# One transformer block with log-sparse attention: score slot of zeros written once, ScalarE measures four entering groups, half-width base matmuls, new instruction orders

**Trace summary.** The page is one execution under the profiler, slowest core; times in us unless marked ns, Lnnn a source line. Parts: engine busy times, 40 slices in busy tenths (PEclk is TensorE's granted clock), DMA queues, the critical chain, the costliest instruction groups (busy, mean ns, idle before and its releaser), DMA issues.

```text
span 226.3 us, 3606 instructions
## 1 busy us (share of the span) xinstructions
PE 184.1 (81%) x1108; PEld 93.4 (41%) x1108; DVE 180.6 (80%) x451; ACT 111.6 (49%) x311; POOL 161.8 (72%) x197
## 2 busy tenths in 40 slices
PE   7688985739090998778999999499997799999961
PEld 2223523212020643532645634364464366364840
DVE  5869999999999959999569986760598679866562
ACT  2354755410010035595589468315982725655980
POOL 7342228776799959999999999489297997835031
PEclk9969999985769569999999999758999999999997
DMA  6920000599897899983944399798586710100002
GB/s 183 263 66 0 0 3 1 146 212 216 197 217 197 209 233 225 232 183 107 219 104 127 86 224 234 218 227 209 130 198 142 158 33 0 49 1 23 26 24 69
DMA packets 18388, 30.51 MB, mean 135 GB/s; under 512 B 2753, under 2 KB 15042, under 8 KB 16322
## 3 DMA queue, kind: packets, MB, share of 16 engines
q10 hardware_dynamic: 4176, 22.22, 43.3%
q1 hardware_dynamic: 14194, 8.07, 13.3%
HBM read 25.17 MB, written 5.11 MB: 134 GB/s over the span
## 4 chain that ended last, share of the span: by engine, by line
PE 30%; POOL 28%; DVE 16%; DMA 10%; issue 9%; ACT 3%; ACTq 1%; SPq 1%; POOLq 1%; DVEq 0%
POOL ws L662 15%; DMA packed<-wt 8%; DVE qk L869 5%; PE xbank L1187 5%; PE xbank L1178 5%; PE xbank L1168 4%; POOL wt L601 3%; PE xbank L1163 3%; POOL wt L612 3%; DVE qk L875 3%; DVE ws L930 2%; DMA x_all<-x 2%; PE q_bank L1178 2%; PE q_bank L1187 2%; PE v_bank L1178 2%
## 5 line engine op out<-in xcount | busy, mean ns | idle before, releaser
L662 POOL TENSOR_TENSOR ws<-ws 128x1024 f32<-128x1024 f32 (+1 forms) x36 | 76.2, 2117 | 8.0 <-DVE ws L930 7.4
L930 DVE TENSOR_TENSOR ws<-v_bank,ws 128x896 f32<-128x896 f32 (+4 forms) x54 | 48.0, 905 | 3.8 <-DMA ws<-packed 3.8
L1137 PE MATMUL scores<-qk,head_sum 128*32 128x512 f32 (+1 forms) x256 | 28.0, 573 | 6.6 <-DVE es_raw L897 6.3
L1187 PE MATMUL xbank<-hid,wproj 128*128 128x512 f32 (+1 forms) x56 | 26.8, 577 | 1.2 <-ACT hid L799 1.2
L869 DVE SCALAR_TENSOR_TENSOR qk<-q_bank,bias_cols,kT 128x512 f32<-128x512 f32 (+9 forms) x40 | 24.8, 688 | 2.0 <-ACT kT L722 1.9
L1178 PE MATMUL xbank<-xnT_ff,wfc 128*128 128x512 f32 (+1 forms) x48 | 24.3, 598 | 1.8 <-ACT xnT_ff L713 1.2
L875 DVE SCALAR_TENSOR_TENSOR qk<-q_bank,bias_cols,kT 128x1024 f32<-128x1024 f32 x20 | 24.3, 1266 | 0.3 <-issue 0.2
L1168 PE MATMUL xbank<-wo,ws 128*64 128x128 f32 x264 | 23.9, 319 | 0.0
L1163 PE MATMUL xbank<-wo_base,ws_base 17*128 17x128 f32 x52 | 14.9, 373 | 9.9 <-POOL ws L662 6.7
L799 ACT ACTIVATE hid<-hid 128x512 f32<-128x512 f32 (+1 forms) x36 | 20.7, 581 | 1.6 <-POOL ws L662 1.1
L793 ACT ACTIVATE hid<-xbank 128x512 f32<-128x512 f32 (+1 forms) x24 | 13.4, 559 | 12.6 <-PE xbank L1178 8.0
(11 more groups left out here) (146 smaller groups left out, 345.9 us busy)
## 6 DMA issues: line engine op xcount, KB each, us to landing
ws<-packed ACTq DMA_DIRECT2D x16, 1024.0 KB, 7.6
ws<-packed ACTq DMA_DIRECT2D x4, 768.0 KB, 10.7
packed<-wt SPq DMA_DIRECT2D x16, 128.0 KB
ws<-packed ACTq DMA_DIRECT2D x4, 512.0 KB, 5.8
x_all<-x SPq DMA_DIRECT2D x7, 256.0 KB, 5.3
out<-x_all SPq DMA_DIRECT2D x7, 256.0 KB, 2.3
packed<-wt SPq DMA_DIRECT2D x4, 96.0 KB
x_all<-x SPq DMA_DIRECT2D x2, 128.0 KB, 3.3
```

Of the source, the lines that this page charges most:

```text
L662: e.tensor_tensor(out=a, in0=a, in1=b, op=ALU.add).then_inc(merged, 1)
L930: return v.tensor_tensor(out=w, in0=steps_of(tokens, o - o2, slots, [CH, i1 - i0], [1, CH]), in1=w, op=ALU.mult)
L1137: last = t.matmul(scores[32 * j:32 * j + 32, k, :], head_sum[:, half, :], qk[:, u % 2, k, tok:tok + CH], start=half == 0, stop=half == 1)
L1187: last = t.matmul(bank[:, 0:n], wproj[:, f, :], hid[:, g % 2, f, 0:n], start=f == 0, stop=f == FB - 1)
```

**Timings so far.**

| what | value |
|---|---|
| median of 3 runs | 229.02 us (228.38 to 229.28) |
| the profiled execution's own time, its span | 228.11 us, 226.3 us |
| busy: PE, DVE, POOL, ACT | 184.1, 180.6, 161.8, 111.6 us |
| mean granted PE clock, as a share of 2.4 GHz | 0.91 |
| moved by DMA | 30.51 MB, of which spreads 22.22 MB |
| a spread; a pack | 512 to 1024 KB; 64 to 128 KB |

**Reference program.**

```python
x = x + layernorm(attention(layernorm(x)))
x = x + layernorm(spiking_ffn(layernorm(x)))

# attention: 16 heads of 8 numbers, scale sqrt(8)
raw    = einsum('blhd,bmhd->bhlm', q, k)
scores = where(mask, raw, 0.0) / scale      # masked scores are 0, not -inf
out    = einsum('bhlm,bmhd->blhd', softmax(scores), v) @ Wo.T + bo
# mask[i, j]: j == i or j == i - 2**n

# feed forward: 512 hidden
y = square(relu(x @ W_fc.T)) @ W_proj.T     # then five steps of a leaky neuron:
mem = 0.9 * mem + y - (mem > 1);  spikes += mem > 1;  result: spikes / 5
```

**Patch.** Five things are edited.
- The zero slot goes to the front, as slot 0 of the scores in PSUM. DVE writes it once; PE computes only the 10 (even halves) or 11 others. Even halves read 11 slots, odd halves 12 (`in_scores`). The exponents, the sums and the differences move by one slot.
- ACT measures entering groups 3, 4, 5 and 6 (`powers_in`): row sums by four Identity activations with accumulation, the negative mean, then four Square activations with accumulation. POOL then makes no mean for these.
- The base matmul of a block is made in two halves of 64 columns, for the lower and upper 64 tokens.
- Other homes: marks on DVE for groups 2 and 3 in place of 4, 5 and 6; the four squares of group 8 on POOL in place of ACT. The warm-up is 28 matmuls of 256 columns in place of 14 of 512. A stage `keep` exists but is listed nowhere.
- All five order tables are new. Loads: Wo ahead of the feed-forward weights. The tables' lines are left out below but for a few; three places show what they do.

```diff
 ON_DVE = {
-    "marks": (4, 5, 6),
+    "in": (0, 1, 2, 7, 8),
+    "marks": (2, 3),
     "mid": (5, 6, 7, 8),
     "ff": (2, 3, 4, 5, 6, 7, 8),
     "out": (3, 4, 5, 6, 7, 8),
     "relu": (),
 }
-ON_POOL = {"square": (), "sum": (0, 1, 2, 3)}
-ON_PE = {"shift": ()}
+ON_POOL = {"square": (8,), "sum": (0, 1, 2, 3)}
 FOLD = ()
-WARM = 14
+KEEP = ()
+WARM, KEEPS = 28, 8
...
-    ("load x", 0), ("load ffn", 0), ("load x", 1), ("load wo", 0), ("load x", 2), ("load x", 3),
+    ("load x", 0), ("load wo", 0), ("load x", 1), ("load ffn", 0), ("load x", 2), ("load x", 3),
...
-    ("turned in", 2), ("norm in", 3), ("keys", 1), ("turned in", 3), ("norm in", 4), ("norm in", 5),
+    ("norm in", 0), ("turned in", 0), ("norm in", 1), ("turned in", 1), ("keys", 0),
+    ("powers in", 3), ("norm in", 2), ("powers in", 4), ("turned in", 2), ("norm in", 3),
+    ("keys", 1), ("exp", 0), ("turned in", 3), ("norm in", 4), ("total", 0), ("keys", 2),
...
-    ("down 1", 8), ("down 2", 8), ("down 3", 8), ("count", 8, 3),
+    ("down", 8, 2), ("down 1", 8), ("down 2", 8), ("count", 7, 3), ("down 3", 8), ("count", 8, 4),
...
+        warm_x = sb("warm_x", [P, 2 * P], BF16)
...
-        qk = sb("qk", [P, 2, SLOTS, HALF])
+        qk = sb("qk", [P, 2, NK, HALF])
...
-        neg_ident = sb("neg_ident", [P, P])
...
+        row_sums = sb("row_sums", [P, G_IN, NB])
...
+        def in_scores(u):
+
+            return NK + u % 2
...
         def measured(n, g):
-            if n == "in":
-                return ln_mom[n], g + 1
             return (ln_mom if g in ON_DVE[n] else ln_power)[n], count_to(n, g, g in ON_DVE[n])
...
-                if n != "in" and g not in ON_DVE[n]:
+                if g not in ON_DVE[n]:
...
+                if g not in ON_DVE["in"]:
+                    return
...
-                                in1=es[:, h, SLOTS, :].unsqueeze(1).to_broadcast([P, n, CH]),
+                                in1=es[:, h, 0, :].unsqueeze(1).to_broadcast([P, n, CH]),
...
-                e.tensor_tensor(out=s_part[:, 0:6, :], in0=es[:, h, 0:6, :], in1=es[:, h, 6:12, :], op=ALU.add)\
+                e.tensor_tensor(out=s_part[:, 0:6, :], in0=es[:, h, 1:7, :], in1=es[:, h, 7:13, :], op=ALU.add)\
...
             def exponent(u):
 
                 h = u % 2
-                act.wait_ge(*shift_made(u))
+                act.wait_ge(shifted, u + 1)
                 if u >= 2:
                     act.wait_ge(wt_ready, CHUNKS * (u - 1))
-                raw = scores[:, 0:SLOTS, :] if u in ON_PE["shift"] else es_raw[:, :, :]
-                s.activation(es[:, h, 1:1 + SLOTS, :], raw, ACT.Exp, scale=SCALE)\
-                    .then_inc(exp_ready, 1)
+                n = in_scores(u)
+                s.activation(es[:, h, 0:n, :], es_raw[:, 0:n, :], ACT.Exp, scale=SCALE).then_inc(exp_ready, 1)
                 act.wait_ge(exp_ready, u + 1)
-                s.activation(es[:, h, 0, :], es[:, h, SLOTS, :], ACT.Identity, scale=float(L - NK))\
+                s.activation(es[:, h, SLOTS, :], es[:, h, 0, :], ACT.Identity, scale=float(L + 1 - n))\
                     .then_inc(all_base, 1)
...
+            def powers_in(g):
+                u, first, n = IN_GROUPS[g]
+                done = upto(ON_DVE["in"], g, False)
+                act.wait_ge(x_in[g], 16)
+                if done > 1:
+                    act.wait_ge(ln_power["in"], done - 1)
+                for i in range(n):
+                    last = s.activation(squares["in"][:, i, :], rows(IN_GROUPS[g])[:, i, :], ACT.Identity,
+                                        accum_out=row_sums[:, g, i:i + 1])
+                last.then_inc(sums_by_act, 1)
+                act.wait_ge(sums_by_act, done)
+                s.activation(neg_mean[:, u, first:first + n], row_sums[:, g, 0:n], ACT.Identity,
+                             scale=-1.0 / (D * float(np.sqrt(D)))).then_inc(mean_by_act, 1)
+                act.wait_ge(mean_by_act, done)
+                for i in range(n):
+                    last = s.activation(squares["in"][:, i, :], rows(IN_GROUPS[g])[:, i, :], ACT.Square,
+                                        scale=1.0 / float(np.sqrt(D)), bias=neg_mean[:, u, first + i:first + i + 1],
+                                        accum_out=power["in"][:, g, i:i + 1])
+                last.then_inc(ln_power["in"], 1)
+
...
-                act.wait_ge(mean_ready, entered(u))
+                act.wait_ge(mean_ready, upto(ON_DVE["in"], entered(u) - 1))
+                act.wait_ge(mean_by_act, upto(ON_DVE["in"], entered(u) - 1, False))
...
             def maximum(u):
                 dve.wait_ge(scores_ready, 2 * u + 2)
                 if u >= 1:
-                    dve.wait_ge(*shift_made(u - 1))
-                v.tensor_reduce(s_max[:, :], scores[:, 0:SLOTS, :].rearrange("p k t -> p t k"), AX.X,
+                    dve.wait_ge(shifted, u)
+                v.tensor_reduce(s_max[:, :], scores[:, 0:in_scores(u), :].rearrange("p k t -> p t k"), AX.X,
                                 ALU.max).then_inc(max_ready, 1)
 
             def shift_scores(u):
                 dve.wait_ge(max_ready, u + 1)
                 if u >= 1:
                     dve.wait_ge(exp_ready, u)
-                v.tensor_tensor(out=es_raw[:, :, :], in0=scores[:, 0:SLOTS, :],
-                                in1=s_max[:, :].unsqueeze(1).to_broadcast([P, SLOTS, CH]),
+                n = in_scores(u)
+                v.tensor_tensor(out=es_raw[:, 0:n, :], in0=scores[:, 0:n, :],
+                                in1=s_max[:, :].unsqueeze(1).to_broadcast([P, n, CH]),
                                 op=ALU.subtract).then_inc(shifted, 1)
...
-                v.tensor_reduce(s_sum[:, :], es[:, h, 0:SLOTS, :].rearrange("p k t -> p t k"), AX.X, ALU.add)\
+                v.tensor_reduce(s_sum[:, :], es[:, h, 1:SLOTS + 1, :].rearrange("p k t -> p t k"), AX.X, ALU.add)\
...
-                v.memset(qk[:, 1, BASE, :], 0.0)
-                v.memset(qk[:, 0, FAR:SLOTS, :], 0.0).then_inc(dve_set, 1)
+                v.memset(es[:, 0, SLOTS - 1, :], 0.0)
+                v.memset(scores[:, 0, :], 0.0).then_inc(dve_set, 1)
                 dve.wait_ge(pool_set, 4)
-                v.tensor_copy(center_bf[:, :], center[:, :])
-                v.tensor_scalar(neg_ident[:, :], ident[:, :], -1.0, None, ALU.mult).then_inc(dve_set, 1)
+                v.tensor_copy(center_bf[:, :], center[:, :]).then_inc(dve_set, 1)
 
...
-                    pe.wait_ge(*scores_read(u - 1))
-                k = slice(0, 8) if g == 0 else slice(8, SLOTS)
+                    pe.wait_ge(shifted, u)
+                k = range(0, 7) if g == 0 else range(7, in_scores(u) - 1)
+                to, k = slice(k.start + 1, k.stop + 1), slice(k.start, k.stop)
                 for half in range(2):
                     for j in range(4):
                         tok = (2 * j + half) * CH
-                        last = t.matmul(scores[32 * j:32 * j + 32, k, :], head_sum[:, half, :],
+                        last = t.matmul(scores[32 * j:32 * j + 32, to, :], head_sum[:, half, :],
                                         qk[:, u % 2, k, tok:tok + CH], start=half == 0, stop=half == 1)
                 last.then_inc(scores_ready, 1)
...
-                    t.matmul(bank[:, cols], ws_base[:, h, (first + i) * P:(first + i + 1) * P],
-                             wo_base[:, u // 2 % 2, :], start=True, stop=False)
+                    for half in range(2):
+                        tok = (first + i) * P + CH * half
+                        t.matmul(bank[CH * half:CH * half + CH, cols], ws_base[:, h, tok:tok + CH],
+                                 wo_base[:, u // 2 % 2, :], start=True, stop=False)
...
-                    last = t.matmul(bank[:, :], warm_x[:, 0:P], warm_x[:, :], start=True, stop=True)
+                    last = t.matmul(bank[:, 0:2 * P], warm_x[:, 0:P], warm_x[:, :], start=True, stop=True)
```

240 lines of the change are left out of this document (121 added, 119 removed), and 33 rows, old and new, of tables (ACT_ORDER, PE_ORDER).

**Predicted.** Bound by a chain over all engines: late first attention, some 120 us of POOL and PE work, fixed tail. Last attention ends at 185.5, plus tail 25.2 gives 210.7, plus 1.8 around the span 212.5; forecast 213 us, range 204 to 224.

**Outcome.** New time over old: 0.954, so faster.

The changed kernel takes 219.54 us (median of 4 runs, 216.39 to 221.21) against 228.8 (4 runs, 228.38 to 229.28); the ratio is 0.954, 95% interval 0.948 to 0.960. Run once more beside other kernels it took 220.06 against 227.95, ratio 0.964 (0.959 to 0.968). So it is 8 to 9 us faster; 16 were forecast. The time lies within the range, the sign is right, and 6.5 us are missing. (Ratios leave out runs more than 1.5% above the fastest of their kernel, and medians keep them; where a kernel's runs lie far apart, a ratio rests on few of them.)

What follows compares the result with a forecast made beforehand.

Steps and rivals of the forecast that it cites:

- Start: Up to the first attention: half 0 goes first on every engine, so it starts at 60.6 instead of 73.69.
- exponents start at 24.0, 1.4 after they could: Half 0's exponents on ACT: held 1.4 by measuring two entering groups, starting at 24.0 against 31.05 before.
- POOL's work: POOL from first attention to last merge: 113.4 us of work plus 10 (4 to 18) idle, ending at 184.0.
- PE's work: PE from first to last attention: 114.7 us of work plus 10 idle, ending at 185.3.
- The one at 145 should not [be cold], 4 blocks, 3 us less: PE's attention at 145, before at the 1.2 GHz level, runs at full clock: 3 us less work.
- The base: Half-width base matmuls on PE: four take 0.30 instead of 0.41, 0.11 less per block, 3.6 us over 32 blocks.
- The scores: PE behind the first attention: half 4's scores add 2.79; fewer columns save 0.35 per half, 1.4 over four.
- Tail: After the last attention: 23.65 us plus 1.5 (0 to 4) for ACT's added marks, 25.2.
- A: Rival, the middle: transfers are the limit and longer queues take back all but 6 us of lead; 223 us, chance 0.14.
- B: Rival: waits nearly vanish, POOL idles 4 and the tail stays 23.65; 206 us, chance 0.09.
- C: Rival, ACT's queue: a norm waiting for group 8's root holds spreads, some 7.5 us per stall; 236 us, chance 0.07.
- D: Rival: base halves run one after the other (13 us), POOL's squares hold the last group (2 to 3); 229, chance 0.04.

Runs made afterwards that it cites:

- measure_dve: The changed kernel with entering groups 3 to 6 measured on DVE again instead of ACT: 219.78 us.
- keep_01: The changed kernel plus small matmuls of zeros on PE, 10 ahead of the first attention and 20 ahead of the second: 216.81 us, ratio 0.950.
- root8: The changed kernel with the root of entering group 8 on POOL ahead of group 0's second merge instead of behind its last: 222.14 us, ratio 0.965.
- square_act: The changed kernel with the last group's four squares on ACT again instead of POOL: 220.5 us, ratio 0.965.

**Why the prediction was right, and where its size was wrong.**

**Start: right.** First attention 61.2 for 60.6. The step "exponents start at 24.0, 1.4 after they could" was off: they followed the shift at once (23.08), since ACT measured a group in 3.2 us and not 3.5, and its copy of the keys was done at 11.96 and not 12.9. By measure_dve the gain of 12.5 us there is not the measuring's. That 61.2 is so near to 60.6 is in part luck: traces that start alike reach it up to 2.7 later. (The first spread, worked out as 33.3, should read 33.0 by its own terms, 30.2 + 2.78; it left at 33.05.)

**POOL's work: right; its idle time, mis-sized.** 113.9 for 113.4. Idle was 14.2 where I took 10 (4 to 18). The 10 had no sum behind it. 4.4 of the 14.2 is the one wait at 104, which keep_01 brings down to 1.6, and there, where the clock holds, the idle is 9.5.

**PE's work: the step that failed.** 121.8 for 114.7, with its idle as told (9.9 for 10). Three terms. "The one at 145 should not [be cold], 4 blocks, 3 us less": the clock did hold at 145, but fell at 82, and the granted clock over the whole stretch is 0.92 as before; these 3 us never came. The base: 0.05 a block and not 0.11; by lines its matmuls are 15.9 in all instead of 17.8 before, 1.9 saved for 3.6, so 1.7 are missing. The scores: 13.1 in the stretch instead of 9.9, 3.2 more where +2.8 and -1.4 were reckoned, 1.8 missing. Nearly all of it is half 4: I reckoned 2.79 - 0.35 for it, the price at full clock, but it stands right behind the first attention, which I had called cold, and took 4.11. (Half 5 ran slow in both kernels: 3.91 before, 2.58 + 1.07 now.) Together 6.5 of the 7.1.

**From last merge to last attention: mis-sized.** 3.6 us for 1.6. Before it was 3.64 as well (199.01 to 202.65); PE stands behind work of other groups then, and I should have kept the row. With 0.6 from the start, 0.5 of POOL's work and 4.2 of its idle this makes the 7.3 by which the last attention (192.9) missed 185.6.

**Tail: right in its size, by an allowance.** 25.2 for 25.2. But the 1.5 had no sum behind it, and ACT was busy 15.4, not some 17. Some 0.5 of the 1.5 goes with PE's clock in the tail, 0.87 for 0.93 before: in keep_01, with the same ACT work and 0.92, the tail is 24.7.

**Rivals.** A: the DMA share stayed at 0.69 and the longest wait of ACT for a pack was 2.1, so the transfers did not take the lead back. But they didn't leave the chain of work that ended last. The third packs of halves 5 and 7 (96 KB each) stand on it from issue to landing, and then a spread; in keep_01 they do as well (7.56, 8.98 and 6.36). The chain's DMA rows from 100 to 200 us (start, duration), in the changed kernel and then before:

```profile
123.53 7.63 DMA packed<-wt
161.93 8.94 DMA packed<-wt
170.94 6.35 DMA ws<-packed
```

```profile
130.72 13.54 DMA packed<-wt
170.47 4.88 DMA packed<-wt
```

So of 18.4 us for packs 16.6 are left, where the prediction counted on the stall of the earlier trace rows to go. No run here shortens them; what that would be worth stays open. B: no. C: its wait was there to the letter (8.9 us, group 8's root after half 0's last merge at 61), and cost nothing, by root8. D: the base's four matmuls take 0.36 and not 0.82, and POOL's squares cost the tail nothing that square_act shows. What took back part of the lead, a clock that falls at another place, I had priced, but only as a loss that goes away. The moved marks, the loads and the warm-up were not tested alone.

**What to carry to other kernels.**

When a change takes PE's work forward past the end of a wait, the wait does not vanish from PE: ask where PE will now stand idle, and price the stretch behind that gap at the lower clock, with everything queued behind it. If a gap of a few us ahead of dense work can't be closed, small matmuls of zeros in it can be cheaper than the gap: 30 of them gave 3.2 us here. And an engine's wait, however long in the list of waits, is a cost only if what stands behind it isn't held by something else too.

**What was not expected of the hardware.**

One kernel's runs differ by 2% (216.4 to 221.2 over ten runs of the changed one, 226.4 to 231.6 over the 50 of the kernel before beside these experiments), and in the changed one time goes with the mean granted clock. Identical instructions in identical order are granted different clocks: square_act edits nothing before the tail, and in its trace PE stands idle for only 0.26 ahead of the second attention and is granted 1.00 from 80 to 90, where the two profiled runs of the changed kernel were granted 0.67 and 0.82 from 80 to 85 and 0.50 from 85 to 90. There the clock fell in the middle of the first attention, the scores behind it ended 0.9 later, and the next gap was gone. So a fall at one place may shift the next (argued from this one trace), and an edit of 1 us can't be read from the time of one run.

A second thing: small matmuls of zeros held the clock at both gaps in which they were put. In keep_01 it is 1.00 from 60 to 70 and from 75 to 140, with a fall between, at 70 to 75 (0.66), behind a wait of PE for DVE of 2.75 us in which nothing was put.
